# Query side of a fused attention kernel: the product that adds the maxima with 64 rows, another order around the transposes, and the low part of x on GpSimd

## The chip, the cores and the metric

The kernel runs on one core of a Trainium2 chip. The metric is the device time of one execution in microseconds; a kernel's time is the median of its runs.

## The reference, cut to what matters

The program is two layers on x (32 x 64 x 512) with a context of the same shape: attention, feed-forward, a second attention, and a projection with experts, each with a residual and a layer norm ahead of it. The change lies in the second attention, on the side of the queries:

```python
qh = jnp.einsum('bcn,oc->bon', q, Wq).reshape(b, HEADS, DIM_HEAD, -1)
...
qh = jax.nn.softmax(qh, axis=-2) * SCALE
kh = jax.nn.softmax(kh, axis=-1)
context = jnp.einsum('bhdn,bhen->bhde', kh, vh)
out = jnp.einsum('bhde,bhdn->bhen', context, qh)
out = out.reshape(b, HIDDEN, -1)
out = jnp.einsum('bcn,oc->bon', out, Wo) + bo[None, :, None]
norm = jnp.maximum(jnp.sqrt(jnp.sum(out * out, axis=1, keepdims=True)), 1e-12)
return out / norm * g * np.sqrt(DIM)
```

Here q is the layer-normed x, with 64 channels, 8 heads and 512 positions per batch. The softmax of the queries runs over the 64 channels of a head. The context and the output projection have been merged into one matrix per batch earlier in the program (the tile M).

## The kernel before, in words

The 32 batches are 16 tiles of two batches, 128 partitions each. The query side takes each tile in 4 slots, one for each block of 128 positions (of both batches). There are 64 slots with the number g; t is the tile and c = 0 to 3 the block in it. Each engine has a loop over g of its own, written out by hand, and runs its instructions strictly in the order of that loop; semaphores join the engines. A slot's work is spread over several turns of the loops:

- TensorE, **queries**(g): six products with 64 rows each (x in a high and a low 16-bit part, the two batches in the two halves of the rows) into psQ, in pairs that run together.
- VectorE, **queries_max**(g): the negated maxima into mq, 16 values in a row of 2 x 32 columns; the other columns are zero.
- TensorE, **shift**(g): the transpose of mq into psR. ScalarE, **shift**(g): its copy into mT (below: the mT copy).
- TensorE, **fold**(g): the product of mT with an indicator matrix (ind), added onto psQ, so that the maximum is taken off. Two products, one for each batch, with 32 rows each.
- ScalarE, **exponentials**(g), from psQ into eq. VectorE, **sums**(g): the sum for each head and its reciprocal rq. GpSimd: the product of the two, qn.
- TensorE, **turn**(g): eight transposes of qn into psX. ScalarE, **transposed**(g): their copy into qT.
- TensorE, **out**(t, j): the products of qT with M for a whole tile, half of them in a slot c=3 and half in the next slot c=0. Then, once a tile: ScalarE's two copies of the result (y and its square) at c=0, the product that sums the squares (ss) on TensorE at c=1, logarithm and power on ScalarE, the scaling z on VectorE (c=3), the addition to x on GpSimd, and the statistics of the new x on VectorE.

The x of the next tile is made ready meanwhile: GpSimd makes the normed x (c=0) and its high part (c=1), and VectorE the low part, the difference of the two (c=2, **low**).

In turn g of its loop TensorE does queries(g), fold(g-1), turn(g-3), a half of out at c=3 or c=0, ss at c=1, and shift(g). ScalarE does exponentials(g-1), transposed(g-3), the mT copy of g, and then at c=0 the result's copies. VectorE does queries_max(g), one of statistics, low or z, and sums(g-1). GpSimd does its step for c and then qn(g-1). psQ, mq, mT, rq, qn and qT have two buffers each, eq three, and psX, psR and psF one.

Of the kernel before, what the change touches and what calls it, by code (L numbers as in the profile page):

```python
# [22 lines left out]
F32, F16, BF16 = mybir.dt.float32, mybir.dt.float16, mybir.dt.bfloat16  # L23
# [3 lines left out]
P = 128  # L27
D = 64
L = 512
HEADS = L // D  # L30
NC = L // P
BATCHES = 32
TILES = BATCHES * D // P
HALF = (slice(0, D), slice(D, P))
# [31 lines left out]
def wait(eng, sem, value):  # L66

    if not isinstance(value, int) or value > 0:
        eng.wait_ge(sem, value)
# [173 lines left out]
def query_low(dve, k, t):  # L243

    q = k.qs
    dve.wait_ge(q.hi_ok, t + 1)
    dve.tensor_tensor(q.xs_lo[t % 2][:, :], q.xn[:, :], q.xs_hi[t % 2][:, :], ALU.subtract).then_inc(q.lo_ok, 1)
# [1081 lines left out]
def query_side(nc, a, k):  # L1329

    with ExitStack() as ctx:
        s = Scope(nc, ctx, "query")
        gbo = s.sb("gbo", [P, 1])
        xs_hi, xs_lo, lo_ok = k.qs.xs_hi, k.qs.xs_lo, k.qs.lo_ok
        mq = [s.sb(f"mq{p}", [P, 2, 32], BF16) for p in range(2)]
        mT = [s.sb(f"mT{p}", [D, P], BF16) for p in range(2)]
        eq = [s.sb(f"eq{i}", [P, 2 * HEADS, D]) for i in range(3)]
        lq = s.sb("lq", [P, 2 * HEADS])
        rq = [s.sb(f"rq{p}", [P, 2 * HEADS]) for p in range(2)]
# [7 lines left out]
        six = s.sb("six", [P, 6])  # L1347
        psQ = [s.ps(f"psQ{i}", [P, 2, 512]) for i in range(2)]
        psX = s.ps("psX", [P, 2, 512])
        psR = s.ps("psR", [D, P], BF16)  # L1350
        psF = s.ps("psF", [P, 512])
        (init_ok, q_ps, mq_ok, r_ps, mT_ok, f_ps, eq_ok, lq_ok, rq_ok, qn_ok, x_ps, qT_ok, o_ps,
         y_ok, sq_ok, ss_ps, ln_ok, inv_ok, z_ok, x_ok, st_ok, mv_ok) = (s.sem(n) for n in (
# [9 lines left out]
        def is_slot(g):  # L1363
            return 0 <= g < SLOTS

        def is_tile(t):
            return 0 <= t < TILES

        @block.vector
        def _(dve):  # L1370
            def low(t):
                wait(dve, q_ps, NC * (t - 1))
                query_low(dve, k, t)

            def queries_max(g):
                dve.wait_ge(q_ps, g + 1)
                wait(dve, r_ps, g - 1)
                dve.tensor_reduce(mq[g % 2][:, :, 0:HEADS], psQ[g % 2][:, :, :].rearrange("p b (h d) -> p b h d", d=D), X,  # L1378
                                  ALU.max, negate=True).then_inc(mq_ok, 1)

            def sums(g):
                dve.wait_ge(eq_ok, g + 1)
                wait(dve, rq_ok, g)
                dve.tensor_reduce(lq[:, :], eq[g % 3][:, :, :], X, ALU.add).then_inc(lq_ok, 1)  # L1384
                dve.wait_ge(lq_ok, g + 1)
                wait(dve, qn_ok, g - 1)
                dve.reciprocal(rq[g % 2][:, :], lq[:, :]).then_inc(rq_ok, 1)  # L1387

            def normalised(u):
                dve.wait_ge(inv_ok, u + 1)  # L1390
                wait(dve, x_ok, u)
                dve.scalar_tensor_tensor(out=z[:, :], in0=inv[:, :], scalar=1e12, in1=y[:, :], op0=ALU.min,
                                         op1=ALU.mult).then_inc(z_ok, 1)

            def stats(u):
                dve.wait_ge(x_ok, u + 1)
                wait(dve, mv_ok, u)
                dve.bn_stats(six[:, :], k.x[:, u, :]).then_inc(st_ok, 1)
                dve.wait_ge(st_ok, u + 1)
                dve.bn_aggr(k.mv[:, u, :], six[:, :]).then_inc(mv_ok, 1)  # L1400

            for p in range(2):
                dve.memset(mq[p][:, :, :], 0.0).then_inc(init_ok, 1)
            dve.tensor_tensor(gbo[:, :], k.g8[:, :], k.bo1[:, :], ALU.mult).then_inc(init_ok, 1)
            for m in range(2):
                dve.tensor_copy(k.AW[:, m, :, RANK:GATE], k.WT[:, m, :, 0:EXPERTS]).then_inc(init_ok, 1)
            dve.wait_ge(init_ok, 5)
            for g in range(LAST):
                t, c = g // NC, g % NC
                if is_slot(g):  # L1410
                    queries_max(g)
                if c == 1 and is_tile(t - 3):
                    stats(t - 3)
                if c == 2 and is_tile(t + 1):
                    low(t + 1)
                if c == 3 and is_tile(t - 2):
                    normalised(t - 2)
                if is_slot(g - 1):
                    sums(g - 1)
                if g == SLOTS:  # L1420
                    dve.wait_ge(k.rs.rstd_ok, 6)
                    tail_normed(dve, k, 0)
                    tail_normed(dve, k, 1)
                if 0 < g - SLOTS <= READY:
                    tail_low(dve, k, g - SLOTS - 1)
                if g == SLOTS + 1:
                    tail_normed(dve, k, 2)
            stats(TILES - 1)

        @block.gpsimd  # L1430
        def _(pool):
            def normed(t):
                query_normed(pool, k, t)

            def high(t):
                wait(pool, q_ps, NC * (t - 1))
                query_high(pool, k, t)

            for g in range(LAST):
                t, c = g // NC, g % NC  # L1440
                if c == 0 and is_tile(t + 1):
                    normed(t + 1)
                if c == 1 and is_tile(t + 1):
                    high(t + 1)
                if c == 3 and is_tile(t - 2):
                    u = t - 2
                    pool.wait_ge(z_ok, u + 1)
                    pool.tensor_tensor(k.x[:, u, :], k.x[:, u, :], z[:, :], ALU.add).then_inc(x_ok, 1)
                if is_slot(g - 1):
                    m = g - 1  # L1450
                    pool.wait_ge(rq_ok, m + 1)
                    wait(pool, x_ps, m - 1)
                    pool.tensor_tensor(qn[m % 2][:, :, :], eq[m % 3][:, :, :],  # L1453
                                       rq[m % 2][:, :].unsqueeze(2).broadcast_to([P, 2 * HEADS, D]),
                                       ALU.mult).then_inc(qn_ok, 1)
                if g == REAR_SLOT:
                    pool.tensor_scalar(k.qs.nmean[:, REAR], k.mv[:, REAR, 0], -1.0, None, ALU.mult).then_inc(k.qs.nmean_ok, 1)
                    begin_x(pool)
                if g == REAR_SLOT + 2:
                    pool.wait_ge(k.qs.nmean_ok, 2)  # L1460
                    end_x(pool)
                if g == FORE_SLOT:
                    begin_f(pool)
                if g == FORE_SLOT + 2:
                    end_f(pool)
# [67 lines left out]
        def _(pe):  # L1533
# [16 lines left out]
            def fold(g):  # L1550
                pe.wait_ge(mT_ok, g + 1)
                for b in range(2):
                    rows = slice(32 * b, 32 * b + 32)
                    mm = pe.matmul(psQ[g % 2][:, b, :], mT[g % 2][rows, :], k.ind[rows, :], start=False, stop=True,  # L1554
                                   skip_group_check=True)
                mm.then_inc(f_ps, 1)

            def turn(g):
                pe.wait_ge(qn_ok, g + 1)
                wait(pe, qT_ok, g)  # L1560
                for b in range(2):
                    for j in range(NC):
                        mm = pe.transpose(psX[:, b, j * P:(j + 1) * P],  # L1563
                                          qn[g % 2][:, b * HEADS + 2 * j:b * HEADS + 2 * j + 2, :].rearrange("p h d -> p (h d)"),
                                          k.ident[:, :])
                mm.then_inc(x_ps, 1)
# [11 lines left out]
            for g in range(LAST):  # L1578
                t, c = g // NC, g % NC
                if is_slot(g):  # L1580
                    queries(g)
                if is_slot(g - 1):
                    fold(g - 1)
                if is_slot(g - 3):
                    turn(g - 3)
                if c == 3 and is_tile(t - 1):
                    out(t - 1, 0)
                    out(t - 1, 1)
                if c == 0 and is_tile(t - 2):
                    out(t - 2, 2)  # L1590
                    out(t - 2, 3)
                if c == 1 and is_tile(t - 2):
                    pe.wait_ge(sq_ok, t - 1)
                    pe.wait_ge(y_ok, t - 1)
                    pe.matmul(psF[:, :], k.blk[:, :], sq[:, :], start=True, stop=True).then_inc(ss_ps, 1)
                if g < 3:
                    idle_products(pe, k, psF[:, :], 3)
                if is_slot(g):
                    shift(g)
                if g == SLOTS + 4:  # L1600
                    idle_products(pe, k, psQ[0][:, 0, :], 5)
# [463 lines left out]
```

## Time and profile before

| | us |
|---|---|
| median of 3 runs | 748.6 (746.2 to 752.27) |
| span of the profiled execution | 747.9 |
| the query side in it, from its first product | 442.7 to about 677 |

No time of its own is given for the profiled execution, so its span stands for it; the median of the runs is 0.7 us above that. Busy shares of the whole span: TensorE 92%, VectorE 81%, ScalarE 65%, GpSimd 50%. In the timeline each line has the start, the duration, engine, line of the kernel, what is written from what, and in square brackets how long the engine was idle ahead of it and what ended that.

### The profile page before, as it was taken

The numbers are of one execution on the slowest core, as the hardware profiler recorded it, in microseconds if no ns is written. First come the engines' busy times: TensorE is split into PE (matmuls) and PEld (weight loads), VectorE is DVE, ScalarE is ACT, GpSimd is POOL, SyncE is SP. The second block draws the span as 40 slices with busy tenths as digits, with TensorE's granted clock in tenths as the row PEclk, the third lists the DMA queues.
The fourth block names the chain that finished last, engine by engine and source line by source line (L and its number), as shares of the span: only waits on it lengthen the run. The fifth ranks groups of instructions, "written<-read, shape, count | busy, mean of one in ns | idle before, by whom it ended". The sixth has DMA issues, their size and how long they took to land. (4 is left out here: it accounts for less than half of the span.)

```text
span 747.9 us, 17919 instructions
## 1 busy us (share of the span) xinstructions
PE 690.3 (92%) x6736; PEld 353.2 (47%) x6736; DVE 606.0 (81%) x973; ACT 489.8 (65%) x885; POOL 377.6 (50%) x328
## 2 busy tenths in 40 slices
PE   6999999999977777799999988999999999987997
PEld 2454545554545555444444434444444444443643
DVE  7888788978745767669999859899999999986455
ACT  4878866676715666576776716787787887874440
POOL 2000009999943575441221317776776777752224
PEclk9999999999999999999999999999999999999999
DMA  6234546556335223014244220000000000015606
GB/s 172 82 126 163 197 158 169 132 150 174 80 82 122 71 76 82 10 35 80 54 79 72 55 39 1 1 2 1 1 2 1 1 2 1 1 30 85 113 1 226
DMA packets 92601, 54.73 MB, mean 73 GB/s; under 512 B 76964, under 2 KB 76964, under 8 KB 92516
## 3 DMA queue, kind: packets, MB, share of 16 engines
q1 hardware_dynamic: 91764, 53.06, 28.0%
q8 instruction: 55, 0.90, 0.5%
q10 hardware_dynamic: 752, 0.52, 0.3%
q14 instruction: 30, 0.25, 0.1%
HBM read 32.00 MB, written 4.19 MB: 48 GB/s over the span
## 5 line engine op out<-in xcount | busy, mean ns | idle before, releaser
L1453 POOL TENSOR_TENSOR query_qn<-query_eq,query_rq 128x1024 f32<-128x1024 f32 x64 | 121.9, 1904 | 52.4 <-DVE query_rq L1387 50.5
L695 ACT ACTIVATE keys_ek<-keys_psK,keys_mk 128x512 f32<-128x512 f32 x128 | 86.8, 683 | 37.5 <-DVE keys_mk L545 35.6
L545 DVE TENSOR_REDUCE keys_mk<-keys_psK 128x2 f32<-128x1024 f32 x64 | 77.9, 1218 | 16.2 <-PE keys_psK L754 15.9
L1378 DVE TENSOR_REDUCE query_mq<-query_psQ 128x16 bf16<-128x1024 f32 x64 | 75.4, 1177 | 4.3 <-PE query_psQ L1541 4.2
L1384 DVE TENSOR_REDUCE query_lq<-query_eq 128x16 f32<-128x1024 f32 x64 | 77.2, 1207 | 1.8 <-ACT query_eq L1472 1.7
L1472 ACT ACTIVATE query_eq<-query_psQ 128x1024 f32<-128x1024 f32 x64 | 65.1, 1017 | 19.0 <-PE query_psQ L1554 19.0
L1563 PE MATMUL query_psX<-all_ident,query_qn 128*128 128x128 f32 x512 | 70.8, 282 | 0.4 <-ACT query_qT L1479 0.4
L765 PE MATMUL keys_psT<-all_ident,keys_ek 128*128 128x128 f32 x512 | 70.8, 282 | 0.0
L777 PE MATMUL keys_psG<-keys_eT,keys_cT 128*64 128x512 f32 x256 | 69.0, 617 | 1.0 <-issue 0.9
L765 PEld LDWEIGHTS keys_psT<-all_ident,keys_ek 128*128 128x128 f32 x512 | 55.5, 142 | 28.2 <-issue 20.0
L1479 ACT ACTIVATE query_qT<-query_psX 128x1024 f32<-128x1024 f32 x64 | 65.4, 1022 | 1.1 <-PE query_psX L1563 1.1
L1199 POOL TENSOR_SCALAR ff_hr<-ff_h,ff_qs 128x1376 f32<-128x1376 f32 x16 | 22.6, 1413 | 80.5 <-DVE ff_qs L1245 77.6
L1563 PEld LDWEIGHTS query_psX<-all_ident,query_qn 128*128 128x128 f32 x512 | 55.6, 142 | 16.1 <-issue 15.2
L1573 PE MATMUL query_psF<-query_qT,all_M 128*64 128x512 f32 x256 | 61.8, 604 | 1.1 <-ACT query_qT L1479 1.1
L510 POOL TENSOR_SCALAR keys_st<-all_ring 128x1024 bf16<-128x1024 f32 (+2 forms) x16 | 60.7, 3795 | 1.3
L498 POOL TENSOR_SCALAR keys_cs_hi<-all_cf 128x512 f16<-128x512 f32 x16 | 10.0, 624 | 94.7 <-DMA all_cf<-in_ctx_dram 87.8
L550 DVE COPY keys_eT<-keys_psT 128x512 f32<-128x512 f32 x80 | 53.2, 681 | 3.0 <-PE keys_psT L765 3.0
L1272 ACT ACTIVATE ff_r<-ff_psG,all_sg 128x512 f32<-128x512 f32 (+1 forms) x48 | 30.8, 642 | 26.8 <-PE ff_psG L1300 25.2
L1300 PE MATMUL ff_psG<-all_wgT,all_ff_xT 128*128 128x512 bf16 (+1 forms) x192 | 45.0, 357 | 0.3 <-PEq L871 0.3
L1305 PE MATMUL ff_psU<-all_wuT,all_ff_xT 128*128 128x512 bf16 (+1 forms) x192 | 45.0, 357 | 0.0
L1314 PE MATMUL ff_psD<-all_wdT,ff_hT 128*128 128x512 bf16 (+1 forms) x176 | 40.7, 379 | 4.2 <-DMA ff_hT<-ff_hq 4.2
L1485 ACT ACTIVATE query_mT<-query_psR 64x128 bf16<-64x128 bf16 x64 | 17.1, 267 | 37.9 <-PE query_psR L1548 37.9
(283 smaller groups left out, 1473.9 us busy)
## 6 DMA issues: line engine op xcount, KB each, us to landing
all_ring<-in_L_ffn_w_down_dram SPq DMA_DIRECT2D x8, 688.0 KB, 4.7
all_ring<-in_L_ffn_w_gate_dram SPq DMA_DIRECT2D x10, 512.0 KB, 4.7
all_ring<-in_L_ffn_w_up_dram SPq DMA_DIRECT2D x10, 512.0 KB, 3.9
all_x_res<-in_x_dram SPq DMA_DIRECT2D x4, 1024.0 KB, 6.5
att_ctx_n<-in_ctx_dram SPq DMA_DIRECT2D x16, 256.0 KB, 3.2
out_dram<-all_x_res SPq DMA_DIRECT2D x16, 256.0 KB, 2.2
all_cf<-in_ctx_dram SPq DMA_DIRECT2D x15, 256.0 KB, 2.7
att_w_nat<-in_L_ffn_W_dram SPq DMA_DIRECT2D x4, 256.0 KB, 4.5
```

The costliest lines, as they stand in the source:

```text
L510: pool.tensor_scalar(st[v % 2][:, 0:w], r, -ROUND, 0.0, ALU.add, ALU.add).then_inc(cast_ok, 1)
L545: dve.tensor_reduce(mk[:, c, :], psK[c % 2][:, :, :], X, ALU.max, negate=True).then_inc(mk_ok, 1)
L695: act.activation(ek[t % 2][b][:, c, :], psK[c % 2][:, b, :], ACT.Exp, bias=mk[:, c, b:b + 1], accum_out=le[t % 2][:, b, c:c + 1]).then_inc ...
L765: mm = pe.transpose(chunk(psT[b], c), chunk(ek[t % 2][b][:, c, :], j), k.ident[:, :])
L777: mm = pe.matmul(psG[HALF[b], :], cT[t % 2][:, j, b * D:(b + 1) * D], eT[b][:, j, :], start=j == 0, stop=j == NC - 1)
L1378: dve.tensor_reduce(mq[g % 2][:, :, 0:HEADS], psQ[g % 2][:, :, :].rearrange("p b (h d) -> p b h d", d=D), X, ALU.max, negate=True).then_in ...
L1384: dve.tensor_reduce(lq[:, :], eq[g % 3][:, :, :], X, ALU.add).then_inc(lq_ok, 1)
L1453: pool.tensor_tensor(qn[m % 2][:, :, :], eq[m % 3][:, :, :], rq[m % 2][:, :].unsqueeze(2).broadcast_to([P, 2 * HEADS, D]), ALU.mult).then_ ...
L1472: act.activation(eq[g % 3][:, :, :].rearrange("p h d -> p (h d)"), psQ[g % 2][:, :, :].rearrange("p b n -> p (b n)"), ACT.Exp).then_inc(eq ...
L1479: act.activation(qT[t % 2][:, :, c * P:(c + 1) * P], psX[:, :, :].rearrange("p b (j n) -> p (b j) n", n=P), ACT.Copy).then_inc(qT_ok, 1)
L1563: mm = pe.transpose(psX[:, b, j * P:(j + 1) * P], qn[g % 2][:, b * HEADS + 2 * j:b * HEADS + 2 * j + 2, :].rearrange("p h d -> p (h d)"), ...
L1573: mm = pe.matmul(psF[HALF[b], :], k.M[:, 2 * t + b, j, :], qT[t % 2][:, b * NC + j, :], start=j == 0, stop=j == NC - 1)
```

## The change

Three edits in the query side. mq gets 2 x 64 columns and mT and psR 128 partitions, so that the two products of fold have 64 rows each, as those of the queries do. The halves of out stand ahead of turn in TensorE's order at c=3 and c=0, and so turn stands directly ahead of shift there. The low part of the next x is made by GpSimd at c=2, ahead of qn, instead of by VectorE; the wait for the queries of the tile two before is not repeated there, since GpSimd has it ahead of the high part.

```diff
--- before.py
+++ after.py
@@ -1332,8 +1332,8 @@
         s = Scope(nc, ctx, "query")
         gbo = s.sb("gbo", [P, 1])
         xs_hi, xs_lo, lo_ok = k.qs.xs_hi, k.qs.xs_lo, k.qs.lo_ok
-        mq = [s.sb(f"mq{p}", [P, 2, 32], BF16) for p in range(2)]
-        mT = [s.sb(f"mT{p}", [D, P], BF16) for p in range(2)]
+        mq = [s.sb(f"mq{p}", [P, 2, D], BF16) for p in range(2)]
+        mT = [s.sb(f"mT{p}", [P, P], BF16) for p in range(2)]
         eq = [s.sb(f"eq{i}", [P, 2 * HEADS, D]) for i in range(3)]
         lq = s.sb("lq", [P, 2 * HEADS])
         rq = [s.sb(f"rq{p}", [P, 2 * HEADS]) for p in range(2)]
@@ -1347,7 +1347,7 @@
         six = s.sb("six", [P, 6])
         psQ = [s.ps(f"psQ{i}", [P, 2, 512]) for i in range(2)]
         psX = s.ps("psX", [P, 2, 512])
-        psR = s.ps("psR", [D, P], BF16)
+        psR = s.ps("psR", [P, P], BF16)
         psF = s.ps("psF", [P, 512])
         (init_ok, q_ps, mq_ok, r_ps, mT_ok, f_ps, eq_ok, lq_ok, rq_ok, qn_ok, x_ps, qT_ok, o_ps,
          y_ok, sq_ok, ss_ps, ln_ok, inv_ok, z_ok, x_ok, st_ok, mv_ok) = (s.sem(n) for n in (
@@ -1368,10 +1368,6 @@
 
         @block.vector
         def _(dve):
-            def low(t):
-                wait(dve, q_ps, NC * (t - 1))
-                query_low(dve, k, t)
-
             def queries_max(g):
                 dve.wait_ge(q_ps, g + 1)
                 wait(dve, r_ps, g - 1)
@@ -1411,8 +1407,6 @@
                     queries_max(g)
                 if c == 1 and is_tile(t - 3):
                     stats(t - 3)
-                if c == 2 and is_tile(t + 1):
-                    low(t + 1)
                 if c == 3 and is_tile(t - 2):
                     normalised(t - 2)
                 if is_slot(g - 1):
@@ -1436,12 +1430,17 @@
                 wait(pool, q_ps, NC * (t - 1))
                 query_high(pool, k, t)
 
+            def low(t):
+                query_low(pool, k, t)
+
             for g in range(LAST):
                 t, c = g // NC, g % NC
                 if c == 0 and is_tile(t + 1):
                     normed(t + 1)
                 if c == 1 and is_tile(t + 1):
                     high(t + 1)
+                if c == 2 and is_tile(t + 1):
+                    low(t + 1)
                 if c == 3 and is_tile(t - 2):
                     u = t - 2
                     pool.wait_ge(z_ok, u + 1)
@@ -1550,8 +1549,7 @@
             def fold(g):
                 pe.wait_ge(mT_ok, g + 1)
                 for b in range(2):
-                    rows = slice(32 * b, 32 * b + 32)
-                    mm = pe.matmul(psQ[g % 2][:, b, :], mT[g % 2][rows, :], k.ind[rows, :], start=False, stop=True,
+                    mm = pe.matmul(psQ[g % 2][:, b, :], mT[g % 2][HALF[b], :], k.ind[HALF[b], :], start=False, stop=True,
                                    skip_group_check=True)
                 mm.then_inc(f_ps, 1)
 
@@ -1581,14 +1579,14 @@
                     queries(g)
                 if is_slot(g - 1):
                     fold(g - 1)
-                if is_slot(g - 3):
-                    turn(g - 3)
                 if c == 3 and is_tile(t - 1):
                     out(t - 1, 0)
                     out(t - 1, 1)
                 if c == 0 and is_tile(t - 2):
                     out(t - 2, 2)
                     out(t - 2, 3)
+                if is_slot(g - 3):
+                    turn(g - 3)
                 if c == 1 and is_tile(t - 2):
                     pe.wait_ge(sq_ok, t - 1)
                     pe.wait_ge(y_ok, t - 1)
```

The function that makes the low part is the same, given another engine:

```python
def query_low(dve, k, t):
    q = k.qs
    dve.wait_ge(q.hi_ok, t + 1)
    dve.tensor_tensor(q.xs_lo[t % 2][:, :], q.xn[:, :], q.xs_hi[t % 2][:, :], ALU.subtract).then_inc(q.lo_ok, 1)
```

## Rows read from the trace of the kernel before

**Rows 1.** Busy times by stretch, query side; columns: PE, PEld, DVE, ACT, POOL, granted clock.
```profile
582.00:596.00 14.00, 13.73 (x91) 6.43 (x90) 13.82 (x17) 11.02 (x17) 10.35 (x8) 1.00 0.00 1
```

**Rows 2.** Groups of instructions from 535 to 700 us: busy, mean ns | idle before.
```profile
L1453 POOL TENSOR_TENSOR query_qn<-query_eq,query_rq 128x1024 f32<-128x1024 f32 x39 | 74.3, 1906 | 28.8 <-DVE query_rq L1387 27.5
...
L1384 DVE TENSOR_REDUCE query_lq<-query_eq 128x16 f32<-128x1024 f32 x38 | 45.8, 1206 | 0.9 <-ACT query_eq L1472 0.9
...
L217 DVE TENSOR_TENSOR all_tl_x_n<-all_tl_x_s,all_tl_x_n 128x512 f16<-128x512 f32 x15 | 11.1, 741 | 2.4 <-ACT all_tl_x_n L209 2.4
...
L247 DVE TENSOR_TENSOR all_wv_wo<-all_wv_wo,all_wk_hi 128x512 f16<-128x512 f32 x4 | 6.1, 1537 | 0.0
```

**Rows 3.** Timeline, weight loads of TensorE's fold in five slots: start, duration, instruction.
```profile
582.78 0.09 PEld L1554 LDWEIGHTS query_psQ<-all_ind,query_mT 32*128 32x128 bf16 x2 [0.42 <-ACT query_mT L1485]
...
585.91 0.09 PEld L1554 LDWEIGHTS query_psQ<-all_ind,query_mT 32*128 32x128 bf16 x2 [0.42 <-ACT query_mT L1485]
...
588.59 0.09 PEld L1554 LDWEIGHTS query_psQ<-all_ind,query_mT 32*128 32x128 bf16 x2 [0.61 <-ACT query_mT L1485]
...
592.61 0.09 PEld L1554 LDWEIGHTS query_psQ<-all_ind,query_mT 32*128 32x128 bf16 x2 [0.42 <-ACT query_mT L1485]
...
596.62 0.09 PEld L1554 LDWEIGHTS query_psQ<-all_ind,query_mT 32*128 32x128 bf16 x2 [0.42 <-ACT query_mT L1485]
```

**Rows 4.** Timeline of the slot c=2 between two of those folds.
```profile
586.23 1.09 PE L1563 MATMUL query_psX<-all_ident,query_qn 128*128 128x128 f32 x8
...
586.35 1.03 ACT L1472 ACTIVATE query_eq<-query_psQ 128x1024 f32<-128x1024 f32 x1 [0.25 <-PE query_psQ L1554]
...
587.36 1.02 ACT L1479 ACTIVATE query_qT<-query_psX 128x1024 f32<-128x1024 f32 x1
...
587.48 0.24 PE L1548 MATMUL query_psR<-all_ident,query_mq 128*64 128x128 bf16 x1 [0.16 <-DVE query_mq L1378]
...
588.28 0.26 ACT L1485 ACTIVATE query_mT<-query_psR 64x128 bf16<-64x128 bf16 x1
```

**Rows 5.** Timeline of the slot c=3 behind it, TensorE.
```profile
588.91 1.09 PE L1563 MATMUL query_psX<-all_ident,query_qn 128*128 128x128 f32 x8
...
589.94 1.94 PE L1573 MATMUL query_psF<-query_qT,all_M 128*64 128x512 f32 x8
...
591.71 0.22 PE L1548 MATMUL query_psR<-all_ident,query_mq 128*64 128x128 bf16 x1
...
592.08 0.38 PE L1541 MATMUL query_psQ<-all_wq_hi,all_wv_wo 64*128 64x512 f16 x2
...
592.30 0.38 PE L1541 MATMUL query_psQ<-all_wq_lo,all_wk_lo 64*128 64x512 f16 x2
```

**Rows 6.** Timeline around the change from slot c=0 to c=1.
```profile
582.13 0.27 ACT L1485 ACTIVATE query_mT<-query_psR 64x128 bf16<-64x128 bf16 x1 [0.89 <-PE query_psR L1548]
...
582.31 0.76 ACT L1490 ACTIVATE query_y<-query_psF,query_gbo,all_g 128x512 f32<-128x512 f32 x1
...
583.54 1.01 ACT L1472 ACTIVATE query_eq<-query_psQ 128x1024 f32<-128x1024 f32 x1
...
584.44 1.01 ACT L1479 ACTIVATE query_qT<-query_psX 128x1024 f32<-128x1024 f32 x1
...
584.99 0.24 PE L1548 MATMUL query_psR<-all_ident,query_mq 128*64 128x128 bf16 x1
```

**Rows 7.** Line 345 of the kernel, its instructions on GpSimd: min/median/max ns.
```profile
L345 POOL TENSOR_TENSOR att_w_lo<-att_w_nat,att_w_hi x4: 1153/1162/1165, 246.8 to 279.4; 128x512 f16<-128x512 f32 x4
```

**Rows 8.** Timeline of the first tile: VectorE's low part, TensorE's shift.
```profile
449.82 1.54 DVE L247 TENSOR_TENSOR all_wv_wo<-all_wv_wo,all_wk_lo 128x512 f16<-128x512 f32 x1
...
453.91 0.24 PE L1548 MATMUL query_psR<-all_ident,query_mq 128*64 128x128 bf16 x1 [1.61 <-DVE query_mq L1378]
```

**Rows 9.** Timeline of the last slots: TensorE's last fold, ScalarE's result.
```profile
661.50 0.39 PE L1554 MATMUL query_psQ<-all_ind,query_mT 32*128 32x512 bf16 x2 [0.36 <-ACT query_mT L1485]
...
664.83 0.78 ACT L1490 ACTIVATE query_y<-query_psF,query_gbo,all_g 128x512 f32<-128x512 f32 x1 [0.85 <-PE query_psF L1573]
```

## The prediction

> **What bounds the kernel now.** I read three views, from coarse to fine. First the busy times by stretch inside the query side [rows 1]: VectorE is busy 13.82 of 14.00 us, TensorE 13.73, ScalarE 11.0, GpSimd 10.35, and the granted clock is 1.00, its upper level of 2.4 GHz. Two engines look full, so this view can't say which one sets the pace. VectorE's figure is also puffed up: its subtraction that makes the low part lasts 1.54 us in this stage, while the same form on the same sizes takes 0.74 us in the stage behind it [rows 2]. A busy engine may be waiting inside its instruction.
>
> So I went to the timeline and followed the five starts of the fold (the product that adds the maxima), taken by its weight load, over one tile [rows 3]: 582.78, 585.91, 588.59, 592.61, 596.62. The gaps are 3.13 (slot c=1 to c=2), 2.68 (into c=3), 4.02 (into c=0) and 4.01 (into the next c=1), in sum 13.84 us for a tile. I write each gap as "from the fold of one slot to the fold of the next" and ask which chain fills it.
>
> The 2.68 gap, where nothing stands between the transposes (turn) and shift, is filled by a chain through ScalarE [rows 4]: fold 585.91, turn 586.23 (0.32 later), whose eight transposes take 1.03 (588.91 to 589.94, [rows 5]), so they end at 587.26; the copy of the transposes (transposed) starts 0.10 later at 587.36; the copy of the maxima (the mT copy) stands behind it in ScalarE's queue and starts 0.92 later at 588.28, although shift, which it copies, ran at 587.48; the next fold starts 0.31 later at 588.59. In sum 0.32 + 1.03 + 0.10 + 0.92 + 0.31 = 2.68, the whole gap. VectorE appears here only as a 0.16 us wait of shift for mq [rows 4], and that wait is covered: the mT copy had to stand behind the other copy until 588.28 anyway.
>
> The 4.02 gap is filled by TensorE alone [rows 5]: 0.32 and 1.03 as above, out from 589.94 to 591.71 (1.77), and 0.90 from shift to the next fold, 592.61. In sum 4.02. Here out stands between turn and shift, and ScalarE makes its 1.02 us copy while out runs, so the mT copy starts right after shift. The 4.01 gap has the same form. The 3.13 gap has turn, the small product of the squares (ss) and shift, 2.21 from fold to shift (582.78 to 584.99), and again about 0.9 [rows 6]. So every gap is explained without VectorE. **The bound is the loop between TensorE and ScalarE**; VectorE happens to fit it with hardly any room.
>
> **The change, part by part.**
>
> *The low part moves from VectorE to GpSimd.* It takes one instruction a tile from VectorE (1.54 us, [rows 2]), with the wait for an earlier tile's queries that now stands in GpSimd's queue already, ahead of the high part. Since no gap has a term of VectorE, that is worth nothing in a tile of the steady state. GpSimd gets it at c=2, ahead of its 1.91 us product that normalises the exponentials (qn) [rows 2]. Its price there: the same form on GpSimd, in another stage, took 1.16 [rows 7]. GpSimd goes from 10.35 busy us to about 11.5 of 14. Who waits for the delay: qn, and behind qn the turn three slots later. Exponentials start 0.44 after their fold (585.91 to 586.35, [rows 4]) and last 1.03; VectorE's sum takes 1.21 and the reciprocal of 16 columns is estimated at 0.3, a little over the 0.27 of the small mT copy [rows 6]; qn takes 1.91. So qn ends about 0.44 + 1.03 + 1.21 + 0.3 + 1.91 = 4.9 after its fold. Its turn comes two gaps and 0.32 later, at least 3.13 + 2.68 + 0.32 = 6.1. The 1.16 fits in the 1.2 left. I take nothing for it; its bounds are 0 and 1.16 a tile.
>
> In the first tile it is worth something: there low at 449.82 delays VectorE's next sum and maximum, and shift waits 1.61 us for mq at 453.91 [rows 8]. At most the 1.54 goes; I take -1.4.
>
> *The fold gets 64 rows in place of 32.* The same columns stream, so its own time stays. The brackets of [rows 3] put every fold's wait down to the mT copy; that holds at 588.59 (copy 588.28 + 0.26 = 588.54), but ahead of 582.78 the copy had been done since 582.40 [rows 6]. What may go is a gap ahead of it: in an unstalled slot the last pair of query products starts at 592.30, pairs are 0.22 apart (592.08, 592.30, [rows 5]), so it has streamed by 592.52, and with a copy of the maxima as early as there the fold starts only at 592.61: 0.09 lost where the row size goes from 64 to 32. The Trainium skill, "TensorEngine Tiling (Array Packing)", Key Properties, says that changing the tiling mode, not merely the tile, drains the engine; the row fits it, and rival B below is what the rule would make of this change. The 0.09 lies on the path only in gaps that TensorE fills. The weights of shift become 128 columns wide and its result 128 partitions high; the two clearings of mq, twice as wide, lie beside the stage's first products and cost nothing. Shift itself is covered wherever the mT copy stands in ScalarE's queue (at c=2 it ends at 587.48 + 0.24 = 587.72 and the mT copy starts at 588.28, 0.56 us of cover). The mT copy takes 0.26 now; copies of 128 partitions and eight times its columns take 1.02 [rows 4], under four times as much, so its time goes by a fixed part and columns, not partitions: 0 to +0.26 a slot, taken as 0.
>
> *Out goes ahead of turn at c=3 and c=0.* Out waits for nothing new: the copies that it reads were queued on ScalarE ahead of the mT copy that the fold before it has waited for. But turn, and with it the copy on ScalarE, now starts 1.77 later, and shift follows turn directly. These two gaps then have the form of the 2.68 gap with out added: 0.32 + 1.77 + 1.03 + 0.10 + 0.92 + 0.31 = 4.45. TensorE's own work in it is only 0.32 + 1.77 + 1.03 + 0.81 = 3.93 (0.81 is the 0.90 from shift to fold without the 0.09), so the 0.09 of the fold is hidden. Against 4.02 and 4.01 that is +0.43 and +0.44.
>
> The c=1 gap changes with it. At c=0 the mT copy is followed on ScalarE by the two copies of the result and only then by the exponentials. The first of those starts 0.18 after the mT copy (582.13, 582.31) and the exponentials 1.23 after that (583.54) [rows 6]. As fold now starts 0.31 after the mT copy, the exponentials start 0.18 + 1.23 - 0.31 = 1.10 after fold, the next copy 0.90 later (583.54 to 584.44) at 2.00, mT 0.92 later, the next fold at 2.00 + 0.92 + 0.31 = 3.23. TensorE's way, 2.21 + 0.81 = 3.02, is shorter. So 3.23 against 3.13: +0.10. The c=2 gap keeps its chain, 2.68.
>
> A tile: 2.68 + 4.45 + 4.45 + 3.23 = **14.81 against 13.84**, +0.97. Counted by slots that have queries, turn and out: 15 at c=3 (t=1 to 15) x 0.43 = 6.5; 14 at c=0 (t=2 to 15) x 0.44 = 6.2; 14 at c=1 x 0.10 = 1.4; together +14.1. At the end, the result of tile 14 starts 664.83 - 661.50 = 3.33 after the last fold [rows 9]; with turn behind out, the copy of turn comes first: 0.32 + 1.77 + 1.03 + 0.10 + 0.92 = 4.14, +0.8, and the rest of the chain hangs on it. With the first tile's -1.4 the sum is **+13.5 us**. The span of 747.9 goes to 761.4; the three runs' median is 0.7 above the span, so 748.6 goes to 762.1.
>
> **The rivals.**
>
> A, VectorE sets the pace. For it: 13.82 of 14.00 [rows 1]. Then each of 15 tiles wins up to the 1.54, and the time is 748.6 - 15 x 1.5 = 726. Against it: each gap is filled without VectorE, and its one wait (0.16) is covered. It would decide if at c=2 the mT copy started as soon as shift was done; it starts 0.56 later. 4%.
>
> B, TensorE's own work sets the pace, and the 0.09 of each slot is won. Then the gaps are 3.93, 3.93, 3.02 and 0.32 + 1.03 + 0.81 = 2.16, in sum 13.04, 0.8 less than now: 748.6 - 15 x 0.8 - 1.4 = 735. It decides if the mT copy need not stand behind the copy of the transposes, which ScalarE's order doesn't allow [rows 4]. 7%. This is what the Trainium skill, "TensorEngine Tiling (Array Packing)", Key Properties, would make of the change by the drain alone; the forecast differs from it in who waits behind the drain, not in the drain.
>
> C, the order costs about half, since the start is smoother than I count, or the later end of the stage is hidden behind the next stage's transfers: +4 to +7, so 753 to 756. 10%.
>
> D, slower still: GpSimd comes late. If the 1.16 of [rows 7] at c=2 pushes qn past its turn each tile, 15 x 1.16 = 17 comes on top, at most 779; decisive once qn ends later than 6.1 after its fold, 1.2 from now. Half of it gives 771. 5%.
>
> That leaves 74% for the forecast, whose own range is 757 to 767 (first tile 0 to -1.5, end of the stage 0 to +0.8, runs scattering by some 3 us).
>
> **How the numbers follow.** Likeliest 762.1. The range 753 to 770 holds the forecast, C, and the lower part of D; below it lie A and B (11%), above it the rest of D. A measurement of this kernel tells about 1%, 7.5 us, from no change: faster is A and B, 0.11; within 1% the part of C under 756, 0.09; slower the rest, 0.80.
>
> **What would show it.** Right: five folds of one tile in the profile after at gaps near 3.2, 2.7, 4.45, 4.45; ScalarE's mT copy directly behind the copy of the transposes in those gaps; VectorE's busy share down by more than a tenth with nothing won; the period of a tile 14.8. The fold's gap behind the queries would be the mT wait, not 0.09. Wrong: gaps at c=3 and c=0 under 4.0 (the copy doesn't hold the mT copy: B); a turn that waits for qn (D); a c=1 gap under 3.1 (the result's copies don't delay the exponentials).

## The result: 767 us, 2.5% slower

| | before | after |
|---|---|---|
| median, us | 749.58 (746.2 to 752.27, 4 runs) | 767.07 (765.72 to 767.85, 4 runs) |
| span of the profiled execution, us | 747.9 | 765.7 |
| its own time, us | not given | 767.52 |

The ratio is 1.0246 with a 95% interval of 1.0219 to 1.0273. Forecast were 762.1 and a range of 753 to 770. Of the 5.0 us between 762.1 and 767.07, 1.0 lies in the base, whose median went from 748.6 to 749.58 with a fourth run; 4.0 lie in the difference, 17.5 in place of 13.5.

In the stretch that answers to [rows 1], VectorE fell from 13.82 to 11.82 busy us of 14, TensorE from 13.73 to 12.81 and ScalarE from 11.02 to 9.80, since a tile's work, the same but for the engine of the low part, is now spread over 15.07 us. Nothing is full any more; columns as in [rows 1].

```profile
582.00:596.00 14.00, 12.81 (x80) 5.54 (x81) 11.82 (x15) 9.80 (x16) 10.23 (x9) 1.00 0.00 0
```

The five folds of one tile, which answer to [rows 3] (the products themselves rather than their weight loads; the timeline of TensorE in the changed kernel):

```profile
577.19 0.39 PE L1552 MATMUL query_psQ<-all_ind,query_mT 64*128 64x512 bf16 x2 [0.47 <-ACT query_mT L1484]
...
580.43 0.39 PE L1552 MATMUL query_psQ<-all_ind,query_mT 64*128 64x512 bf16 x2
...
583.13 0.39 PE L1552 MATMUL query_psQ<-all_ind,query_mT 64*128 64x512 bf16 x2 [0.18 <-ACT query_mT L1484]
...
587.70 0.39 PE L1552 MATMUL query_psQ<-all_ind,query_mT 64*128 64x512 bf16 x2 [0.47 <-ACT query_mT L1484]
...
592.26 0.39 PE L1552 MATMUL query_psQ<-all_ind,query_mT 64*128 64x512 bf16 x2 [0.47 <-ACT query_mT L1484]
```

The gaps are 3.24, 2.70, 4.57 and 4.56, so 15.07 us for a tile. The forecast was 3.23, 2.68, 4.45 and 4.45 in sum 14.81; before it was 13.84. The brackets tell which gaps TensorE itself would have ended sooner: 0.47 us of waiting for the mT copy ahead of the folds behind c=3 and c=0, and 0.18 ahead of the one behind c=2.

The timeline of the last of these gaps (c=0), TensorE and ScalarE, answers to [rows 4] and [rows 5]:

```profile
588.02 1.94 PE L1571 MATMUL query_psF<-query_qT,all_M 128*64 128x512 f32 x8
...
589.89 1.09 PE L1561 MATMUL query_psX<-all_ident,query_qn 128*128 128x128 f32 x8
...
590.82 0.22 PE L1547 MATMUL query_psR<-all_ident,query_mq 128*128 128x128 bf16 x1
...
591.02 1.02 ACT L1478 ACTIVATE query_qT<-query_psX 128x1024 f32<-128x1024 f32 x1 [1.86 <-PE query_psX L1561]
...
591.94 0.27 ACT L1484 ACTIVATE query_mT<-query_psR 128x128 bf16<-128x128 bf16 x1
```

Out follows the fold (587.70) after 0.32, turn follows out after 1.87, the copy of the transposes follows turn after 1.13, and the mT copy stands behind it: shift started at 590.82 and was done at 591.04, yet its copy starts only at 591.94, 0.92 after the other copy, and the fold 0.32 later. ScalarE had been idle for 1.86 us ahead of the copy of the transposes, while TensorE made out. That idle time is what the order before had used. The next gap (c=1), on ScalarE, answers to [rows 6]:

```profile
592.10 0.78 ACT L1489 ACTIVATE query_y<-query_psF,query_gbo,all_g 128x512 f32<-128x512 f32 x1
...
593.33 1.04 ACT L1471 ACTIVATE query_eq<-query_psQ 128x1024 f32<-128x1024 f32 x1
...
594.23 1.05 ACT L1478 ACTIVATE query_qT<-query_psX 128x1024 f32<-128x1024 f32 x1
...
595.14 0.32 ACT L1484 ACTIVATE query_mT<-query_psR 128x128 bf16<-128x128 bf16 x1
```

The exponentials at 593.33 start 1.07 after their fold (592.26; forecast 1.10), because the result's two copies stand ahead of them, and both later copies follow without a pause, to the fold at 595.51.

Where the 17.8 us of span went shows in three marks of either trace: the first fold, the fold of the last slot of tile 1 (g=7), and ScalarE's last power; the last fold of before is in [rows 9]. Before:

```profile
445.83 0.39 PE L1554 MATMUL query_psQ<-all_ind,query_mT 32*128 32x512 bf16 x2
...
468.05 0.39 PE L1554 MATMUL query_psQ<-all_ind,query_mT 32*128 32x512 bf16 x2
...
676.84 0.72 ACT L1502 ACTIVATE query_inv<-query_ln,all_half_ln 128x512 f32<-128x512 f32 x1
```

After, with its last fold:

```profile
446.79 0.38 PE L1552 MATMUL query_psQ<-all_ind,query_mT 64*128 64x512 bf16 x2
...
467.14 0.39 PE L1552 MATMUL query_psQ<-all_ind,query_mT 64*128 64x512 bf16 x2 [0.47 <-ACT query_mT L1484]
...
678.12 0.39 PE L1552 MATMUL query_psQ<-all_ind,query_mT 64*128 64x512 bf16 x2 [1.23 <-ACT query_mT L1484]
...
694.37 0.72 ACT L1501 ACTIVATE query_inv<-query_ln,all_half_ln 128x512 f32<-128x512 f32 x1
```

From the first fold to g=7 it took 22.22 us before and 20.35 after (-1.9); from there to the last fold 193.45 and 210.98 (+17.5); from the last fold to the last power 15.34 and 16.25 (+0.9). The first fold came 1.0 later in this execution, and behind the last power 0.3 came on top.

### The profile page after: what moved, and what is told of

It reads as the page before. It is cut to its first block and busy times, and to the rows that moved or that the text cites. A ratio compares the mean times of both kernels' runs of the same rounds, so it can differ in the third digit from the quotient of the medians.

```text
span 765.7 us, 17878 instructions
## 1 busy us (share of the span) xinstructions
PE 688.6 (90%) x6709; PEld 352.5 (46%) x6736; DVE 591.9 (77%) x958; ACT 488.6 (64%) x885; POOL 394.5 (52%) x343
## 5 line engine op out<-in xcount | busy, mean ns | idle before, releaser
L1552 PE MATMUL query_psQ<-all_ind,query_mT 64*128 64x512 bf16 x128 | 24.9, 386 | 18.7 <-ACT query_mT L1484 17.9
```

## The experiments

Six kernels, each timed beside the kernel before. The gaps between folds are read from each timeline in the middle of the stage, all as those above:

| kernel | c=1 | c=2 | c=3 | c=0 | tile | median, us | ratio to before (95%) |
|---|---|---|---|---|---|---|---|
| before | 3.13 | 2.68 | 4.02 | 4.01 | 13.84 | 748.9 to 749.6 | |
| after | 3.24 | 2.70 | 4.57 | 4.56 | 15.07 | 767.07 | 1.0246 (1.0219 to 1.0273) |
| order alone | 3.22 | 2.68 | 4.55 | 4.55 | 15.00 | 769.02 | 1.0263 (1.0226 to 1.0300) |
| after, order undone | 3.02 | 2.69 | 4.04 | 4.02 | 13.77 | 745.24 | 0.9954 (0.9933 to 0.9975) |
| after, mT copy first at c=3 | 3.24 | 2.69 | 3.93 | 4.55 | 14.41 | 759.78 | 1.0148 (1.0122 to 1.0174) |
| low part alone | 3.13 | 2.68 | 4.02 | 4.01 | 13.84 | 748.03 | 0.9992 (0.9975 to 1.0009) |
| 64 rows alone | 3.01 | 2.70 | 4.03 | 4.03 | 13.77 | 747.57 | 0.9984 (0.9963 to 1.0005) |
| order undone, shift in halves | 3.04 | 2.68 | 3.93 | 3.91 | 13.56 | 740.86 | 0.9895 (0.9862 to 0.9928) |

**The order alone.** The kernel before with this edit in TensorE's loop:

```diff
+                if c == 3 and is_tile(t - 1):
+                    out(t - 1, 0)
+                    out(t - 1, 1)
+                if c == 0 and is_tile(t - 2):
+                    out(t - 2, 2)
+                    out(t - 2, 3)
                 if is_slot(g - 3):
                     turn(g - 3)
-                if c == 3 and is_tile(t - 1):
...
```

> The kernel before with out ahead of turn at c=3 and c=0 and nothing else. Theory 1 (ScalarE's queue: the copy of the maxima stands behind the copy of the transposes that the late turn has just released): the gaps between folds are those of the changed kernel, near 3.24, 2.70, 4.56 and 4.56, a tile takes 15.0 to 15.1 us, and the time is 766 to 770, a little more than the changed kernel since the first tile keeps VectorE's low part. Theory 2 (the low part on GpSimd holds up qn and so turn): a tile stays at 13.8 and the time near 750. Theory 3 (the product with 64 rows and the 128-wide transpose are dearer): also near 750.

769.02 us, ratio 1.0263: the whole loss and a little more, with VectorE's low part and the product with 32 rows in place. Theories 2 and 3 fall. The timeline of its c=3 gap, TensorE:

```profile
586.00 1.94 PE L1573 MATMUL query_psF<-query_qT,all_M 128*64 128x512 f32 x8
...
587.87 1.09 PE L1563 MATMUL query_psX<-all_ident,query_qn 128*128 128x128 f32 x8
...
588.89 0.24 PE L1548 MATMUL query_psR<-all_ident,query_mq 128*64 128x128 bf16 x1
```

Out takes 1.87 up to turn, and turn 1.02 up to shift. The 1.87 comes back in the next run.

**The order undone.** The changed kernel with turn ahead of out again, all else kept:

```diff
+                if is_slot(g - 3):
+                    turn(g - 3)
                 if c == 3 and is_tile(t - 1):
...
-                if is_slot(g - 3):
-                    turn(g - 3)
```

> The changed kernel with turn ahead of out again; the 64 rows and the low part on GpSimd stay. Theory 1: all of the loss goes. The gap of c=1 falls to 2.95 (no 0.09 ahead of fold, and nothing lost from ss to shift), c=2 stays at 2.7, c=3 and c=0 stay at 4.0, where the 0.09 won ahead of fold is lost again from out (64 columns) to shift (now 128 columns); a tile takes 13.65 to 13.75, the time is 744 to 748. Theory 2: it is as slow as the changed kernel or slower, since turn then comes sooner after qn. Theory 3: the loss of the two parts stays, a tile at 15.

745.24 us, ratio 0.9954: all of the loss gone, and 0.5% better than before. A tile takes 13.77, just above the 13.65 to 13.75 expected; c=1 gave 3.02 in place of 2.95, since there too the fold now waits for the mT copy. The timeline of TensorE in its c=3 gap:

```profile
585.16 1.94 PE L1571 MATMUL query_psF<-query_qT,all_M 128*64 128x512 f32 x8
...
587.03 0.23 PE L1547 MATMUL query_psR<-all_ident,query_mq 128*128 128x128 bf16 x1
...
587.64 0.38 PE L1540 MATMUL query_psQ<-all_wq_lo,all_wk_lo 64*128 64x512 f16 x2
...
587.85 0.38 PE L1552 MATMUL query_psQ<-all_ind,query_mT 64*128 64x512 bf16 x2
```

Here both prices of a change of size can be read off. From the last pair of query products to the fold it is 0.21, no more than from pair to pair; with 32 rows it was 0.31 (592.30 to 592.61, [rows 5] and [rows 3]). So the 64 rows do win 0.10. But from out to shift it is 1.87, where [rows 5] has 1.77 (589.94 to 591.71): shift's weights now have 128 columns and out's 64. The two cancel, and c=3 and c=0 stay at 4.0.

**The copy of the maxima first, at c=3 alone.** The changed kernel with this edit in ScalarE's loop:

```diff
+                if c == 3 and is_slot(g):
+                    shift(g)
                 if is_slot(g - 3):
                     transposed(g - 3)
-                if is_slot(g):
+                if c != 3 and is_slot(g):
                     shift(g)
```

> The changed kernel, and at c=3 alone ScalarE makes the copy of the maxima ahead of the copy of the transposes. Theory 1: the gap of c=3 falls from 4.56 to TensorE's own work, 3.95 to 4.05, the gaps of c=0, c=1 and c=2 stay at 4.56, 3.24 and 2.70; a tile takes 14.4 to 14.6, the time is 757 to 761. Theories 2 and 3, in which TensorE waits for qn or for its own dearer products: the gap of c=3 stays at 4.56 and the time at 767 or above.

759.78 us, inside the 757 to 761 expected. The gap of c=3 is 3.93, just under the 3.95 to 4.05 expected, and the others are as expected. The folds of this kernel:

```profile
573.51 0.39 PE L1554 MATMUL query_psQ<-all_ind,query_mT 64*128 64x512 bf16 x2 [0.47 <-ACT query_mT L1484]
...
576.75 0.39 PE L1554 MATMUL query_psQ<-all_ind,query_mT 64*128 64x512 bf16 x2
...
579.44 0.39 PE L1554 MATMUL query_psQ<-all_ind,query_mT 64*128 64x512 bf16 x2 [0.17 <-ACT query_mT L1484]
...
583.37 0.38 PE L1554 MATMUL query_psQ<-all_ind,query_mT 64*128 64x512 bf16 x2
...
587.92 0.39 PE L1554 MATMUL query_psQ<-all_ind,query_mT 64*128 64x512 bf16 x2 [0.47 <-ACT query_mT L1484]
```

c=3 (579.44 to 583.37) takes 3.93 and its fold has no wait in brackets; c=0 behind it still takes 4.55 and waits 0.47. Shift and ScalarE in the c=3 gap:

```profile
582.56 0.22 PE L1549 MATMUL query_psR<-all_ident,query_mq 128*128 128x128 bf16 x1
...
582.82 0.28 ACT L1484 ACTIVATE query_mT<-query_psR 128x128 bf16<-128x128 bf16 x1 [1.91 <-PE query_psR L1549]
...
582.99 1.02 ACT L1478 ACTIVATE query_qT<-query_psX 128x1024 f32<-128x1024 f32 x1
```

The mT copy starts 0.26 after shift and the other copy behind it. With TensorE's order untouched, one change of place in ScalarE's queue gives back the 0.64 of that gap. That settles the mechanism: it is the queue of ScalarE, and not GpSimd, the rows or out itself. From the first fold to the last the profile of this run is 9.8 us shorter than that of the changed kernel (221.5 against 231.3), close to 15 x 0.64; the medians differ by only 7.3. In its profile the first fold came 1.4 later and 2.0 more passed behind the last power, which stays unexplained.

**The low part alone**, the kernel before with query_low on GpSimd at c=2 as in the change:

> The kernel before with the low part on GpSimd and nothing else. Theory 1: VectorE is no bound in the steady state, so a tile stays at 13.84 (to 0.05) though VectorE gets 1.5 us of it free; the first tile wins 1 to 2.5, the time is 747 to 749. VectorE as the bound would give 15 x 1.5 less, some 727. Theory 2: a turn waits for qn, gaps of c=3 or c=0 grow, and the time is above 752.

748.03 us, ratio 0.9992 with 1 inside the interval, and the gaps are those of before to 0.01. VectorE's busy us in the stretch of [rows 1] fell from 13.82 to 12.85 and GpSimd's rose from 10.35 to 11.25, for nothing in a tile. VectorE at 99% was no bound. The first tile did win; the timeline of GpSimd's low and two shifts there:

```profile
449.46 0.24 PE L1547 MATMUL query_psR<-all_ident,query_mq 128*64 128x128 bf16 x1 [0.63 <-DVE query_mq L1374]
...
450.26 1.16 POOL L247 TENSOR_TENSOR all_wv_wo<-all_wv_wo,all_wk_lo 128x512 f16<-128x512 f32 x1
...
451.94 0.24 PE L1547 MATMUL query_psR<-all_ident,query_mq 128*64 128x128 bf16 x1
```

Shift came 2.48 after the one ahead of it, where [rows 8] had a wait of 1.61 and 3.95 between the two. In the profile some 2.4 us are won up to g=7, but the medians are only 0.9 us apart, and the interval ends at 1.9 us won.

**The 64 rows alone**, the kernel before with mq, mT, psR and fold as in the change:

> The kernel before with the 64-row product alone (mq, mT and psR wider); the order and VectorE's low part stay as before. Theory 1: the gap of c=1 falls from 3.13 to about 3.0, c=2 stays at 2.7 (ScalarE's copies), c=3 and c=0 stay at 4.0 (0.09 won ahead of fold, 0.10 lost from out to the wider shift), if VectorE can follow: it then has 13.75 for work of about 13.7. A tile takes 13.75 to 13.84, the time is 746 to 750. If the switch ahead of fold were worth its 0.09 in every slot and nothing came in its place, a tile would take 13.48 and the time would be 743.

747.57 us, ratio 0.9984, unresolved from 1, and a tile at 13.77. As expected the 0.10 ahead of fold is won at c=1 only; at c=3 and c=0 the wider shift takes it back, and at c=2 ScalarE's copies hide it. VectorE, at 13.83 of 14, could still follow.

**Shift in halves.** The kernel with the order undone and two transposes of 64 columns:

```diff
-                pe.transpose(psR[:, :], mq[g % 2][:, :, :].rearrange("p b n -> p (b n)"), k.ident16[:, :]).then_inc(r_ps, 1)
+                for b in range(2):
+                    mm = pe.transpose(psR[HALF[b], :], mq[g % 2][:, b, :], k.ident16[:, :])
+                mm.then_inc(r_ps, 1)
```

> The kernel of the run with the order undone (64 rows, low part on GpSimd, turn ahead of out), and shift is made as two transposes of 64 columns each, into the two halves of the partitions, as out's products are. Theory 1 with a price for the change of the column size: between out and shift nothing changes size any more, so shift starts 1.77 instead of 1.87 after out's start, and the gaps of c=3 and c=0 fall from 4.03 to 3.90 to 3.95; the gaps of c=1 and c=2 stay at 3.0 and 2.7, as ScalarE's copies fill them. A tile takes 13.5 to 13.65, the time is 741 to 744. If the 0.10 is of another making (the wider weights themselves), nothing changes, 745, or the second transpose costs up to 0.1 in each slot, 749.

740.86 us, ratio 0.9895 (0.9862 to 0.9928): better than both kernels, and just under the 741 to 744 expected. TensorE in its c=3 gap:

```profile
582.72 1.94 PE L1573 MATMUL query_psF<-query_qT,all_M 128*64 128x512 f32 x8
...
584.49 0.23 PE L1548 MATMUL query_psR<-all_ident,query_mq 128*64 128x128 bf16 x2
...
585.09 0.38 PE L1540 MATMUL query_psQ<-all_wq_lo,all_wk_lo 64*128 64x512 f16 x2
...
585.31 0.38 PE L1554 MATMUL query_psQ<-all_ind,query_mT 64*128 64x512 bf16 x2
```

Out to shift is 1.77 again (before 1.77, with one wide transpose 1.87), and the fold still follows the last pair after 0.22. The two half transposes cost no more than the wide one: the next products start 0.16 later (584.65). The gaps fall by 0.11 each, to 3.93 and 3.91, and the others stay. At c=1 a change of size now stands ahead of shift: it starts 2.20 after fold (575.66 to 577.86), where the run with the order undone has 2.10 (591.88 to 593.98). It is hidden but for 0.02, since fold waited for the mT copy there.

## Why the prediction was right, and the term that was off

- *What bounds it.* Right: the loop between TensorE and ScalarE. The run with the low part alone shows that VectorE's 99% was no bound (rival A), and the run with the mT copy first at c=3 shows the place in the queue that was named.
- *The low part.* Nothing in a tile, as forecast, and GpSimd had more room than I counted: the product qn that starts at 583.90 in the changed kernel ends at 585.80 and its turn comes at 589.89, 4.1 us later. Turn itself moved back, and the two gaps between are not the two shortest, from which the forecast took its 6.1. Rival D had no place to come about.
- *The first tile.* Right that it wins, but the size was wrong: -2.4 for the -1.4 forecast. (Up to g=7 only -1.9 is left of it, as the last gap there is the first slow one at c=3, 4.57 for 4.01.) Before, two gaps were long: the one with the stall, 3.95 (450.89 to 454.84), and the one behind it, 3.82; in the changed kernel they are 2.69 and 2.76. The forecast had the stall alone and put nothing down for a fall of the granted clock behind it: in the stretch from 456 to 470 us of before the mean was 0.91, part of it at the lower level of 1.2 GHz (0.50 from 456 to 458), and 0.88 with the order alone, which keeps the stall; in the changed kernel it is 1.00. The run with the 64 rows alone shows how the 2.4 divides. It keeps the stall (below, 1.73) but not the fall, and there the first gap is 3.95 and the second 2.69. So the stall is worth about 1.26, and the lower clock about 1.1 (3.82 against 2.69). That the stall brings the fall about isn't shown, as this run has the one without the other. The stretch of before, of after, and of the run with the 64 rows alone with its shift (columns as in [rows 1]):

```profile
456.00:470.00 14.00, 13.46 (x86) 6.75 (x86) 12.55 (x15) 9.90 (x16) 10.96 (x9) 0.91 0.00 1
```

```profile
456.00:470.00 14.00, 12.64 (x82) 5.76 (x82) 11.60 (x14) 9.10 (x14) 12.77 (x15) 1.00 0.01 1
```

```profile
452.34 0.23 PE L1548 MATMUL query_psR<-all_ident,query_mq 128*128 128x128 bf16 x1 [1.73 <-DVE query_mq L1378]
...
452.00:466.00 14.00, 12.76 (x89) 6.36 (x90) 13.55 (x17) 9.73 (x16) 11.62 (x10) 1.00 0.00 1
```

- *The 64 rows.* Right that the 0.09 ahead of fold is real (0.10 measured) and hidden by the new order. The mT copy of 128 partitions takes 0.27, so nothing was added there.
- *Out ahead of turn.* The mechanism was right. **The step that was mis-sized is the 1.77 for out in the sum 0.32 + 1.77 + 1.03 + 0.10 + 0.92 + 0.31.** I took it from out to shift, where both have 64 columns and nothing changes. In the new order turn, with 128 columns, follows out, and that takes 1.87; the gap is 4.56 instead of 4.45. I had priced the change of the row size at fold and not looked for a change of the column size. The Trainium skill, "TensorEngine Tiling (Array Packing)", Key Properties, says that changing the tiling mode drains TensorE. The runs fit it for the column size as for the row size (1.77 and 1.87 behind the same out).
- *The sum.* Between g=7 and the last fold +17.5 was measured. Two gaps of 0.11, with 0.02 at c=2 and 0.01 at c=1, make 0.26 a tile more than the 0.97 forecast, 3.6 us over 14 tiles. The last c=3 gap, which has no queries in it, was only 3.69 before (657.81 to 661.50) and is 4.57 now (673.55 to 678.12), +0.88 in place of 0.43. The end of the stage cost 0.9 for the 0.8 forecast: the result of tile 14 starts 4.24 after the last fold, the same 0.10 above 4.14.
- *Rivals B and C.* B's gap of 3.93 exists, but only where the mT copy goes first. That the figure fits is partly luck: out takes 1.87 for the 1.77 counted, and turn takes 0.93 up to a shift of 128 columns (589.89 to 590.82) for the 1.03 counted, and the two cancel. C's smoother start is real and too small (1.0 more than counted).

What stays open: why the granted clock falls in the first tile in some of these executions, and why the low part alone, whose profile shows 2.4 us won in the first tiles, has a median only 0.9 lower.

## What to carry to other kernels

When two engines look full, take one instruction that occurs once a slot and explain each of its gaps as a sum of a chain; an engine that is in no sum is no bound there, and work taken from it wins nothing there, however busy it looks; in the first tile, where VectorE did stand in the chain, it won. Before moving work on one engine's order, write down what its consumer has queued behind it: long work put ahead of a producer leaves the consumer idle and then makes the next, urgent copy stand behind the late one. And compare row and column sizes of neighbours in TensorE's order: each change cost about 0.1 us here, and an edit that removes one can make another.

## What the runs showed of the hardware that was not expected

A change of the column size alone costs what a change of the row size costs: from out (64 columns) to a 128-column transpose or turn it is 1.87 us, to a transpose of 64 columns 1.77. It is the change and not the width: from turn to a shift of 64 columns it is 1.02 (order alone), to one of 128 columns 0.93 (the changed kernel). Two transposes of 64 columns side by side take no longer than one of 128: the next products start 0.16 and 0.17 later (584.65 and 587.20). And VectorE's scaling z, with two inputs from SBUF, took 1.92 us beside GpSimd's qn in the changed kernel and ended 0.54 after it (qn 583.90 to 585.80, z 584.42 to 586.34), as the low part did before (qn 586.43 to 588.33, low 587.34 to 588.88, 0.55 after it). With no qn beside it, at the end of the stage, z took 0.69 (688.05 and 695.12), and qn took 1.90 either way. The Trainium skill, "SBUF — State Buffer", Who interferes with whom, says that a VectorE instruction with two SBUF inputs contends with a GpSimd instruction that reads SBUF. The ends of z and low, 0.54 and 0.55 behind that of qn, fit it.
